# A transformer layer on eight cores: residual of the last stage by GpSimd, weight sums behind the gated sums, earlier requests, and another order of attention blocks

### What does this kernel compute?

```python
def attn(h):
    q = (h @ Wqa) @ Wqb                       # latent 1536, heads of 64 + 64 (rope)
    c_kv, k_pe = split(h @ Wkva, [512, 64])
    k_nope, v = split(c_kv @ Wkvb, [64, 128])  # per head
    q_pe, k_pe = rope(q_pe), rope(k_pe)        # k_pe is shared by all heads
    scores = causal(q_full @ k_full.T * 128 ** -0.5)
    return concat(softmax(scores) @ v) @ Wo

def ffn(h):
    return (silu(h @ w_gate.T) * (h @ w_up.T)) @ w_down.T

x = x + attn(layernorm(x))
x = x + ffn(layernorm(x))
```

### Which lines change?

In the last stage, yacc is no longer filled from DRAM. The first product of a quarter's tile, in each half of the columns, is written to it by a copy from PSUM. The residual is loaded by ScalarE's DMA queue into two new buffers (xadd) of two tiles each, and GpSimd adds it to yacc between its weight sums, in blocks 1 to 3 and 5 to 7. In the first half quarter "22" is held negated until product 6 of block 3, which turns its sign, so the residual is subtracted there. GpSimd's weight sums of the first block wait for the end of the last gated sums. The mask table dmask has a place of its own and is requested at the start. The first x and attn tiles of the output projection are requested after the last attention job of their own block of queries, not after the last job but one. The order of attention blocks within a head is 3, 1, 2, 0 in place of 3, 0, 2, 1. The whole diff:

```diff
--- before.py
+++ after.py
@@ -56,7 +56,7 @@
     return seq + kv(7)
 
 
-JOB_ORDER = ((0, 3), (1, 0), (0, 2), (1, 1), (1, 3), (0, 0), (1, 2), (0, 1))
+JOB_ORDER = ((0, 3), (1, 1), (0, 2), (1, 0), (1, 3), (0, 1), (1, 2), (0, 0))
 
 
 def attention_units(NP):
@@ -178,6 +178,7 @@
         sm = at("sm", 32, F32)
         bnb = at("bnb", 24, F32)
         epsb = at("epsb", 1, F32)
+        dmask = at("dmask_s", 256, BF16)
         common = place[0]
 
         assert common <= 2048
@@ -252,7 +253,6 @@
         hsum = at("hsum", HR * 512, BF16)
         lnl = at("lnl", 2 * 512, F32)
         rl = at("rl", 2 * 512, F32)
-        dmask = at("dmask_s", 256, BF16)
         astage = at("astage", 4 * 512, BF16)
 
         spot(0)
@@ -287,10 +287,11 @@
         raw22[0] = at("raw22a", 4096, BF16)
         gop[0] = at("gop0", 4096, BF16)
         wq[6] = at("wq6", 4096, BF16)
-        spot(36)
+        spot(32)
+        xadd = [at("xadd0", 2 * 512, F32), None]
         gop[1] = at("gop1", 4096, BF16)
         wq[7] = at("wq7", 4096, BF16)
-        spot(56)
+        xadd[1] = at("xadd1", 2 * 512, F32)
         gop[2] = at("gop2", 4096, BF16)
         yacc = at("yacc", 8 * 4 * 512, F32)
         raw21 = at("raw21", 4096, BF16)
@@ -358,6 +359,7 @@
         sGl = [sem(f"sGl{k}") for k in range(GSL)]
         sBs, sDp, sDa = sem("sBs"), sem("sDp"), sem("sDa")
         sYc = [sem(f"sYc{k}") for k in range(8)]
+        sXa, sXg = [sem("sXa0"), sem("sXa1")], sem("sXg")
         sEnd = sem("sEnd")
 
 
@@ -496,8 +498,17 @@
         def down_order(b):
             return (2, 4, 5, 7, 1, 3, 6) if b == 0 else (7, 4, 5, 1, 3, 2, 6)
 
+        RESIDUAL_AFTER = {6: ("22", 1), 4: ("21", 0), 1: ("11", 0), 3: ("12", 0)}
+
+        def residual_of(b, m):
+            if m not in RESIDUAL_AFTER:
+                return None
+            cc, later = RESIDUAL_AFTER[m]
+            return (((b + later) % NSB - 1), cc, (b + later) // NSB) if (b + later) % NSB in (1, 2) else None
+
         prod_end, sum_no, adds_upto, add_before, group_done = {}, {}, [], {}, {}
-        n_add, newest = 0, {}
+        res_groups, res_after, res_before, touched = [], {}, {}, set()
+        n_add, newest, res_new = 0, {}, {}
         for b in range(NBL):
             for pos, m in enumerate(down_order(b)):
                 prod_end[b, m] = 8 * (7 * b + pos + 1)
@@ -509,10 +520,21 @@
                             key = (q, cc, j)
                             if key in newest:
                                 add_before[len(adds_upto), cc] = newest[key]
+                            if key in res_new:
+                                res_before[len(adds_upto), cc] = res_new.pop(key)
+                            if (b // NSB,) + key not in touched:
+                                touched.add((b // NSB,) + key)
+                                add_before[len(adds_upto), cc] = 0
                             n_add += 1
                             newest[key] = n_add
                             group_done[b // NSB, q, cc, j] = n_add
                         adds_upto.append(n_add)
+                group = residual_of(b, m)
+                if group:
+                    for j in range(4):
+                        res_after[len(res_groups), j] = newest[group[0], group[1], j]
+                        res_new[group[0], group[1], j] = 4 * len(res_groups) + j + 1
+                    res_groups.append(group)
 
         def y_group(q, cc, dh):
             h, n = int(cc[0]) - 1, 2 * dh + int(cc[1]) - 1
@@ -1146,15 +1168,26 @@
                     for q in range(NQ):
                         for j in range(4):
                             e.wait_ge(sDp, t + 1)
+                            bk = P8[t % 8]
                             for cc, sign in DOWN[m][1]:
                                 y = y_tile(q, cc, j)
-                                e.wait_ge(sYc[C_PLACE[q, cc]], 48 if b >= NSB else 16)
-                                if (t, cc) in add_before:
-                                    e.wait_ge(sDa, add_before[t, cc])
+                                if add_before[t, cc] == 0:
+                                    if b >= NSB:
+                                        e.wait_ge(sYc[C_PLACE[q, cc]], 16)
+                                    e.tensor_copy(out=y, in_=bk).then_inc(sDa, 1)
+                                    continue
+                                e.wait_ge(sDa, add_before[t, cc])
+                                if (t, cc) in res_before:
+                                    e.wait_ge(sXg, res_before[t, cc])
+                                if b < NSB and cc == "22":
+                                    if m == 6 and b == NSB - 1:
+                                        e.tensor_tensor(out=y, in0=bk, in1=y, op=ALU.subtract).then_inc(sDa, 1)
+                                        continue
+                                    sign = -sign
                                 if sign > 0:
-                                    e.tensor_tensor(out=y, in0=P8[t % 8], in1=y, op=ALU.add).then_inc(sDa, 1)
+                                    e.tensor_tensor(out=y, in0=bk, in1=y, op=ALU.add).then_inc(sDa, 1)
                                 else:
-                                    e.tensor_tensor(out=y, in0=y, in1=P8[t % 8], op=ALU.subtract).then_inc(sDa, 1)
+                                    e.tensor_tensor(out=y, in0=y, in1=bk, op=ALU.subtract).then_inc(sDa, 1)
                             t += 1
             e.wait_ge(sEnd, 1)
 
@@ -1331,19 +1364,24 @@
                 e.dma_start(out=bass.AP(y_d, (tile_order[k] + j) * 128 * D + n * 512, [[D, 128], [128 * D, cnt], [1, 512]]),
                             in_=y_tile(q, cc, j, cnt)).then_inc(sYc[C_PLACE[q, cc]], 16)
 
-            def y_reload(q, cc):
-                k, n = y_group(q, cc, 1)
-                e.wait_ge(sYc[C_PLACE[q, cc]], 32)
-                e.dma_start(out=y_tile(q, cc, 0, 4),
-                            in_=bass.AP(x2_sc, k * 128 * D + n * 512, [[D, 128], [128 * D, 4], [1, 512]])
-                            ).then_inc(sYc[C_PLACE[q, cc]], 16)
-
+            def residual_load(k):
+                q, cc, dh = res_groups[k]
+                row, n = y_group(q, cc, dh)
+                for half in range(2):
+                    if k:
+                        e.wait_ge(sXg, 4 * (k - 1) + 2 * half + 2)
+                    e.dma_start(out=xadd[half][:], in_=bass.AP(x2_sc, (row + 2 * half) * 128 * D + n * 512,
+                                                               [[D, 128], [128 * D, 2], [1, 512]])).then_inc(sXa[half], 16)
+
+            e.wait_ge(sPr, 7 * NV_)
+            e.wait_ge(sGt, 9 * 2 * NG)
+            for k in range(len(res_groups) // 2):
+                residual_load(k)
             ended = [(q, cc) for cc in ("11", "12", "21", "22") for q in range(NQ)]
-            for k, (q, cc) in enumerate(ended):
+            for q, cc in ended:
                 y_store(q, cc, 0, 0, 4)
-                if k:
-                    y_reload(*ended[k - 1])
-            y_reload(*ended[-1])
+            for k in range(len(res_groups) // 2, len(res_groups)):
+                residual_load(k)
             for q, cc in ended:
                 for j in range(4):
                     y_store(q, cc, 1, j, 1)
@@ -1455,6 +1493,16 @@
             part_load(raw21, 1, 0, 0, sR21)
             e.wait_ge(sPr, 7 * (NV_ - 1) + 3)
             part_load(raw12, 0, 1, 0, sR12)
+            def residual_adds(group):
+                k = res_groups.index(group)
+                q, cc, dh = group
+                for j in range(4):
+                    y = y_tile(q, cc, j)
+                    e.wait_ge(sXa[j // 2], 16 * (k + 1))
+                    e.wait_ge(sDa, res_after[k, j])
+                    e.tensor_tensor(out=y, in0=y, in1=xadd[j // 2][:, (j % 2) * 512:(j % 2 + 1) * 512],
+                                    op=ALU.subtract if dh == 0 and cc == "22" else ALU.add).then_inc(sXg, 1)
+
             for b in range(NBL):
                 r11, r22 = raw11[b % 2], raw22[b % 2]
                 pairs = {1: (r11, r22, ALU.add), 3: (raw12, r22, ALU.subtract), 4: (raw21, r11, ALU.subtract),
@@ -1473,12 +1521,15 @@
                     if b:
                         e.wait_ge(sDp, prod_end[b - 1, m])
                     else:
-                        e.wait_ge(sPr, 7 * NV_ - 1 if m == 4 else 7 * NV_)
+                        e.wait_ge(sPr, 7 * NV_)
+                        e.wait_ge(sGt, 9 * 2 * NG)
                     x, w, op = pairs[m]
                     e.tensor_tensor(out=wq[m][:], in0=x[:], in1=w[:], op=op).then_inc(sBs, 1)
                     if b + 1 < NBL and m == (4 if b else 7):
                         e.wait_ge(sBs, sum_no[b, m])
                         part_load(raw21, 1, 0, b + 1, sR21)
+                    if b and residual_of(b - 1, m):
+                        residual_adds(residual_of(b - 1, m))
                     if b + 1 < NBL and m == 6:
                         e.wait_ge(sBs, sum_no[b, m])
```

(28 more changed lines are left out.)

### What did one profiled run look like?

One profiled execution on the slowest core, in us unless ns is written; L12 is line 12 of the kernel. 1 busy time (PEld: TensorE's weight loads), 2 busy tenths in 40 slices (PEclk: granted clock), 3 DMA queues, 4 the chain that ended last, 5 costly groups with the idle time before them and its releaser, 6 DMA issues.

```text
span 4043.6 us, 61998 instructions; the slowest of 8 cores (4021.8 to 4043.6 us)
## 1 busy us (share of the span) xinstructions
PE 3807.1 (94%) x18903; PEld 1817.4 (45%) x19280; DVE 2631.3 (65%) x4092; ACT 1293.7 (32%) x1746; POOL 1458.3 (36%) x898
## 2 busy tenths in 40 slices
PE   6998997999999799999999999999999889997998
PEld 3444454555554344444444444444444334443443
DVE  4315766777777544677677777777776876665665
ACT  3323117888888823322222222222222100000000
POOL 0000113444333400454544444444544444443440
PEclk9999999999999999999999999999999999998999
DMA  9274315877200645533333333333333565686555
GB/s 233 93 158 134 82 62 89 108 107 108 43 22 23 127 158 181 128 79 79 79 85 83 79 79 87 80 87 89 79 79 79 194 215 190 200 289 229 190 185 177
DMA packets 195053, 491.98 MB, mean 122 GB/s; under 512 B 44464, under 2 KB 130608, under 8 KB 155312
## 3 DMA queue, kind: packets, MB, share of 16 engines
q0 software_dynamic: 23760, 160.70, 22.8%
q1 hardware_dynamic: 151008, 295.83, 22.4%
q10 hardware_dynamic: 19968, 31.46, 2.3%
HBM read 499.74 MB, written 148.90 MB: 160 GB/s over the span
## 4 chain that ended last, share of the span: by engine, by line
PE 79%; ACT 7%; DVE 5%; issue 4%; DMA 4%; ACTq 0%; POOL 0%; DVEq 0%; SPq 0%; POOLq 0%
PE psW L740 19%; PE bank L740 14%; PE psW L806 9%; PE bank L806 6%; PE psW L560 6%; ACT pring L1243 6%; PE stg L740 5%; PE psW L673 4%; PE psW L711 4%; PE psW L637 3%; PE bank L654 2%; PE stg L806 2%; PE bank L711 2%; DMA y<-yacc 1%; DMA xring<-x 1%
## 5 line engine op out<-in xcount | busy, mean ns | idle before, releaser
L1243 ACT ACTIVATE pring<-psW,bnd 128x1024 bf16<-128x1024 f32 (+3 forms) x640 | 602.7, 982 | 77.5 <-PE psW L637 28.2
L1442 POOL TENSOR_TENSOR wsumu<-rawu 128x1024 bf16<-128x1024 bf16 x160 | 373.3, 2349 | 386.1 <-PE bank L740 198.0
L1442 POOL TENSOR_TENSOR wsumg<-rawg 128x1024 bf16<-128x1024 bf16 x160 | 337.0, 2121 | 402.6 <-PE psW L740 190.5
L1399 POOL TENSOR_TENSOR accf<-accf,hsum 128x512 f32<-128x512 f32 (+3 forms) x256 | 228.7, 893 | 401.6 <-DVE hsum L953 392.6
L654 PE MATMUL bank<-pring,vbuf 128*128 128x512 bf16 (+3 forms) x1240 | 331.8, 347 | 2.9 <-ACT pring L1243 0.4
L806 PE MATMUL psW<-wq,gop 128*128 128x512 bf16 x1256 | 283.3, 381 | 30.9 <-DVE yacc L1157 29.5
L1155 DVE TENSOR_TENSOR yacc<-psW,yacc 128x512 f32<-128x512 f32 x320 | 211.4, 687 | 148.8 <-PE psW L806 115.2
L740 PE MATMUL psW<-xs,wsumg 128*128 128x512 bf16 x1262 | 291.8, 380 | 1.1 <-issue 0.2
L740 PE MATMUL psW<-xs,wsumu 128*128 128x512 bf16 x1248 | 289.8, 379 | 1.7
L740 PE MATMUL bank<-xs,wsumg 128*128 128x512 bf16 x1001 | 232.5, 379 | 1.3
L1155 DVE TENSOR_TENSOR yacc<-bank,yacc 128x512 f32<-128x512 f32 x240 | 158.6, 687 | 87.0 <-PE bank L806 86.5
(11 more groups left out here) (241 smaller groups left out, 6566.6 us busy)
## 6 DMA issues: line engine op xcount, KB each, us to landing
gop<-gated_sc SPq DMA_DIRECT2D x112, 1024.0 KB, 5.7
gated_sc<-gsum SPq DMA_DIRECT2D x64, 896.0 KB, 6.2
xring<-x SPq DMA_DIRECT2D x32, 1024.0 KB, 8.6
wdb_sc<-wd POOLq DMA_DIRECT2D x32, 1024.0 KB, 13.4
rawg<-wg POOLq DMA_DIRECT2D x32, 1024.0 KB, 8.6
rawu<-wu POOLq DMA_DIRECT2D x32, 1024.0 KB, 10.0
xres<-x SPq DMA_DIRECT2D x16, 1024.0 KB, 5.4
x_sc<-xres SPq DMA_DIRECT2D x16, 1024.0 KB, 5.9
```

Of the source, the lines that this page charges most:

```text
L1243: e.activation(out=two(pring, (u % PR) * 1024 + c, 512 - c), in_=two(psW, (u % 2) * 1024 + c, 512 - c), func=AF.Exp, bias=bnd[:, col:col + ...
L1399: e.tensor_tensor(out=out[:, o + c:o + 512], in0=accf[:, o + c:o + 512], in1=hsum[:, h + c:h + 512], op=ALU.add).then_inc(sAp, 1)
L1442: e.tensor_tensor(out=wsum[mat][:, k * 1024:(k + 1) * 1024], in0=r[:, a * 1024:(a + 1) * 1024], in1=r[:, b * 1024:(b + 1) * 1024], op=op). ...
```

### What were the times without the change?

| | before |
|---|---|
| time, median of 2 | 4044.09 us (4043.66 to 4044.53) |
| the profiled execution's own time | 4045.13 us |
| its span, slowest core (core 6) | 4043.6 us |
| spans of the 8 cores | 4021.8 to 4043.6 us |
| mean granted TensorE clock, core 6 | 0.986 |
| TensorE busy | 3807.1 us (94%) |
| VectorE busy | 2631.3 us (65%) |
| ScalarE busy | 1293.7 us (32%) |
| GpSimd busy | 1458.3 us (36%) |
| HBM traffic over the span | 160 GB/s |

### What was predicted before the run?

It took TensorE as the last stage's bound, its products nearly gapless except for two waits. Its sum, 4044 - 29.5 - 21.2 - 5 - 1 with 1 us for the slow clock, was given as 3987; it predicted 3988 us, 3972 to 4006.

### What happened to the run time?

Change in run time: -1.6%.

The kernel after against the kernel before: ratio 0.9837, 95% interval 0.9808 to 0.9867. The kernel after took 3980.54 us in the median (7 executions, 3978.64 to 3984.53). The kernel before took 4043.2 us in the same comparison (8, 4040.30 to 4044.53) and 4040.06 us in that of the experiments (15, 4038.04 to 4046.32). The profiled execution of after took 3980.54 us, its slowest core spans 3979.0 us, and the eight cores lie within 9 us (3970.0 to 3979.0) where those of before lay within 22 us.

The account below looks back on a forecast made before the run.

Parts of the forecast that it names:

- The wait at the last stage's start goes to 0 to 2 us: Last stage's start: TensorE's 29.48 us wait for the first adds into yacc falls to between 0 and 2 us.
- The wait in the middle goes: Middle of the last stage: TensorE's 21.17 us wait, behind a 37.41 us reload of yacc, goes with the reload.
- The stores of the first half were not in the way: Last stage: a store has at least 28 us before its tile is written again.
- The clock after the two gaps costs 1 us: Last stage: 1 us is counted in the sum for the slow clock after TensorE's two gaps.
- GpSimd's residual adds fit in and slow nobody: Last stage: 64 residual adds, about 1 us each, fit GpSimd's idle time; VectorE's PSUM adds were not slowed beside weight sums.
- The strongest way to slower: Last stage: copies and GpSimd's adds block each other at SBUF, 448 tiles' adds slip, 4150 us; slower given 0.01.
- 5 us at the projection and 1 us at dmask: Projection: about 5 us of the 7.58 us atile wait; before attention: 1 us of the 7.4 us dmask wait.
- The order of attention blocks is worth 0, give or take 4: Attention: the new order of blocks counts as 0 us, give or take 4.
- The attention term: Attention: the new block order's share of the forecast, counted as 0 us, give or take 4.

### Why the forecast time was right, and why some of its steps were not

The forecast was 3988 us, 56 us less than before, with a range of 3972 to 4006; measured were 3980.5 us, 60 us less than the 4040.1 us of before. The main cause is that TensorE's two waits in the last stage are gone: 21.4 us in the mean over the cores (29.5 on the slowest) at its start, and 14.5 to 21.2 us in its middle. With the changes of the last stage alone the kernel took 3994.5 us (one execution), 46 of the 60 us. The new order of attention blocks alone gave 8 us (4032.4 us, three executions). The last 6 us are what remains. They were not run alone, but the order by itself loses 3 us in a longer wait for atile, the first attn tiles of the output projection, and with the earlier request that wait is gone.

Step by step:

- **The wait at the last stage's start goes to 0 to 2 us: right in its size; its cause was only half seen.** The forecast laid it to GpSimd's bf16 weight sums holding up VectorE's gated sums, and named the loads of yacc only as something that the adds need as well. The hold-up is real: with the loads of yacc taken away and the gate left out (the gate is the new wait of the weight sums for the last gated sums), single gated sums last 8.15 and 24.06 us beside weight sums of 8 us, and the kernel takes 4014 us in place of 3980. But with the gate alone added to the kernel before, the gated sums were all undisturbed and the time stayed at 4040.9 us (ratio 1.0019, 0.9998 to 1.004). The second cause is the loads of yacc. Six of the eight, 1 MB each, were issued by SyncE ahead of the last gated store, and TensorE waited 18 to 23 us on every core for the load behind that store (of gop, the gated sums that the next product reads). Whether the loads of yacc did this by their place in SyncE's queue or by their bytes is not shown. In the mean over the cores TensorE waited 21.4 us in the kernel before, 20.4 with the loads alone, 22.4 with the hold-up alone, and 0 with neither. The slowest core of before showed the one, its core 3 the other, and four cores some of both.
- **The wait in the middle goes: right.** It was 21.2 us on the slowest core, behind a reload of yacc that took 37.4 us to land. No core waits there after; it is still there, with 13.7 to 22.7 us, where the gate alone was added. The stores of the first half were not in the way, as forecast: VectorE never waits for one.
- **The clock after the two gaps costs 1 us: too low.** In a wait of some 20 us the granted clock falls to 0.50 (1.2 of 2.4 GHz), and the first matmuls behind it last 0.63 us in place of 0.38. On the slowest core the last stage took 840.5 us before, and 785.5 us after on core 0, the slowest there: 55 us less, of which the two waits are 51. That puts this term nearer 4 us, an estimate from the difference of these numbers.
- **GpSimd's residual adds fit in and slow nobody: right.** They take 1.27 us each, not the 1 us that was estimated, 79 us in all; VectorE waited 0.9 us for them in the whole stage, and its adds from PSUM take 0.69 us as before. The strongest way to slower, copies and adds blocking each other, did not come: the copies last 0.68 us, beside a weight sum too, and the residual adds 1.26 to 1.29 us throughout.
- **5 us at the projection and 1 us at dmask: right within 2 us.** On the core of the forecast the wait of 7.9 us at the projection became 3.0 us (2.8 for the last normalisation, 0.2 for the tile). The mask's wait of 7.3 us became one of 6.9 us for the query tiles requested just ahead of it, on core 2.
- **The order of attention blocks is worth 0, give or take 4: wrong.** It is worth 11 us of attention (767.4 us from the first to the last scores, 778.6 before), 8 us of the time when changed alone. TensorE's wait for exp falls from 42.2 us in 70 waits to 25.4 in 46; in the middle pairs of heads it falls from about 4.5 us to 2.1 us each. The jobs alternate between the two heads of a pair: the blocks 3, 0, 2, 1 twice over before, 3, 1, 2, 0 twice over after. So this is the order over a pair, and not within one head as the description of the change has it. Block 0 has four units, all on the diagonal. The old order put it between block 3 and block 2, the new one behind block 2 and ahead of block 3 or at the seam of a pair. Why just these places cost less was not taken further; that it is the order, and not the requests, is shown.

The errors of size went opposite ways, so that the time came out as close as it did is in part luck. The attention term missed 8 us of gain. The last stage was put at 51.7 us, the waits of the slowest core and 1 us of clock. That core gained a little more than this, but the other cores of before lost less in their waits (their last stage took 823 to 835 us), and the time of the slowest core fell by 46 us. The forecast's sum as written also comes to 3986.3 and not 3987; nothing hangs on that.

The Trainium skill's page "SBUF — State Buffer", section "SBUF: two separate sides", says that VectorE and GpSimd take a shared pair of ports by an exclusive lock, that the loser is blocked for the whole instruction of the other, and that VectorE's operations with two inputs from SBUF fall under it against a GpSimd operation that reads SBUF. The traces agree in which instructions are hit: the gated sums with two SBUF inputs stretch to 7.63, 8.15 and 24.06 us, the one from f32 inputs too, while adds with one input from PSUM keep their 0.68 us. They differ in the length: the 8 us ones span one of GpSimd's instructions, but the 24.06 us spans three.

The Trainium skill's page "DMA: Bandwidth & Descriptors", section "Queues, rings and completion order", says that each DMA engine takes an issuer's descriptors in ring order. No row here shows the rings themselves. What the trace shows is that the issue kept its order: the last gated store, ready at 3204.9, was issued at 3220.55, when the same engine had been issuing six earlier loads of 1 MB for 21.9 us.

### What carries over to other kernels?

Read the same wait on every core before naming its cause: here the slowest core showed an engine held up and another core a store and a load that came late behind bulk loads, and curing the first alone gave nothing. When a wait ends by a join, list all that must be there at that moment and when each would have come without the one named; the gain of a cure is only the distance to the next of them. Do not request bulk loads just ahead of the store and load that the next product waits for: make them smaller, later or needless. The change did all of this at once and used another queue as well, so what the queue alone is worth is not shown. The order of short and long attention blocks is a knob worth a run, even where no row gives its price.

### What was not expected of the hardware?

- One VectorE bf16 sum, 0.42 us long when undisturbed, lasted 24.06 us: by the profile it began 0.13 us ahead of a GpSimd sum of 7.92 us, and it ended only after three such sums, when GpSimd had to wait for a DMA. With the yacc loads taken away and no gate, one sum on each of five cores lasted 24.00 to 24.34 us in the same way. So the cost of such a meeting is not bounded by one instruction of the other engine while GpSimd has the next one ready. It is not always so long: other gated sums got in between two of GpSimd's sums that followed each other at once, and lasted 8.15 us.
- A DMA request can hold up its issuing engine: on core 3 of the kernel before, SyncE took 0.92 us to issue the first two 1 MB loads of yacc, and 21.90 us for the six that it began 9 us later.
- A copy of a 128x512 f32 tile from PSUM to SBUF on VectorE takes 0.684 us, the same as an add of it to an SBUF tile (0.688 us): leaving out the add's second input saves nothing on that engine.
- An f32 add of 128x512 in place on GpSimd takes 1.27 us.
